# One gather in 64 moved from GpSimd to single-row transfers of SyncE in a five-layer graph network

## The diff under test

In the passes SAGE0, SAGE1 and LINEAR GpSimd leaves out the last tile of each octet's last group. SyncE fetches the 128 rows of that tile instead: it reads the row numbers from SBUF into registers, 32 at a time, and issues a transfer of one row for each, into a buffer of its own, `side`; the first 64 at the octet's first group and the other 64 at its fifth, each time behind the refill of the index buffer. `side` is free again when TensorE has summed the octet's last group. At the start the 3,328 row numbers, one column of the source table per octet, are copied to a table in DRAM in transposed order, and from there 64 at a time to SBUF. TensorE takes the last tile's rows from `side`, and waits for the 128 transfers ahead of that group.

```diff
+BESIDE = (SAGE0, SAGE1, LINEAR)
...
+        sideI = sb("sideI", [1, P], I32)
+        side = sb("side", [P, HID])
...
+            def landed_by(self, k, r, turns):
+                of = [16 * UT * 2 - 16 * (r == 3 and pass_ in BESIDE) for pass_ in range(k + 1)]
+                return self.octet(of[k], NOCT * sum(of[:k]) + (0, 16 * UT, of[k])[turns])
...
+                def side_indices(half_, row):
+                    part = slice(half_ * (P // 2), (half_ + 1) * (P // 2))
+                    sp.dma_start(sideI[:, part], tab_side[row, part]).then_inc(side_index[half_], 16)
+
+                def beside(k, e, half_):
+                    table, width = {SAGE0: (tab_h0, C), SAGE1: (tab_h1, HID), LINEAR: (tab_h3, C)}[k]
+                    held(sp, sp_turns, (summed[1], Group(e.u, e.c - e.s + OCT - 1).pairs(NPAIR * k - 2)))
+                    held(sp, sp_turns, (side_index[half_], e.octet(16, 16 * (1 + NOCT * BESIDE.index(k)))))
+                    for p in range(half_ * (P // 2), (half_ + 1) * (P // 2), 32):
+                        _, rows_ = nc.values_load_multi_w_load_instructions(sideI[:, p:p + 32], engines=[sp.engine])
+                        for r, row in enumerate(rows_):
+                            sp.dma_start(side[p + r:p + r + 1, 0:width], table[bass.ds(row, 1), 0:width])\
+                                .then_inc(side_in[k][half_], 16)
+                    side_indices(half_, bass.ds(e.octet(1, 1), 1))
...
                             if s == 0:
                                 if not first:
                                     refill(k, e)
+                                if k in BESIDE:
+                                    beside(k, e, 0)
                                 if j is not None and early:
                                     early(j, B)
                             if s == 4:
                                 refill(k, e)
+                                if k in BESIDE:
+                                    beside(k, e, 1)
                                 if j is not None and late:
                                     late(j, B)
...
+                    if k:
+                        held(sp, sp_turns, (stored, stores(B, k, NCH)))
...
+                last_of = tab_src[:, 0:NG * UT].rearrange("p (q t) -> p q t", t=OCT * UT)[:, :, OCT * UT - 1]
+                sp.dma_start(tab_side[0:NOCT, :].rearrange("q p -> p q"), last_of).then_inc(side_stored, 16)
+                sp.dma_start(tab_side[NOCT:NOCT + 1, :].rearrange("q p -> p q"), last_of[:, 0:1]).then_inc(side_stored, 16)
                 spread_rows()
+                sp.wait_ge(side_stored, 32)
...
-                        for t in range(UT):
+                        for t in range(UT - (k in BESIDE and s == OCT - 1)):
                             column = (s % 4) * UT + t
                             gather(tab, ring[e.r][:, t, 0:width], ixS[s // 4][:, column:column + 1], landed[e.r])
...
+                    rows_ = lhs[:, u, 0:M] if last_rows is None or u < UT - 1 else last_rows[:, 0:M]
+                    last = mm(place[0:M, :], rows_, onehot[h][:, u, :], start=(u == 0), stop=(u == UT - 1))
...
+                    apart = k in BESIDE and e.s == OCT - 1
+                    if apart:
+                        held(pe, pe_turns, *((side_in[k][half_], e.octet(16 * P // 2, 16 * P // 2)) for half_ in range(2)))
+                    tile_sums(e.h, lhs, M, place, side if apart else None)
```

More of the change, by code:

```diff
@@ L105, in gnn_kernel @@
         tab_rel = nc.dram_tensor("tab_rel", (NRT * P, P), BF16, kind="Internal").ap()
+        tab_side = nc.dram_tensor("tab_side", (NOCT + 1, P), I32, kind="Internal").ap()
         tab_src = nc.dram_tensor("tab_src", (P, (NG + 4) * UT), I32, kind="Internal").ap()
@@ L300, in gnn_kernel @@
         attr_in = pair("attr_in")
+        side_stored, side_index = sem("side_stored"), pair("side_index")
+        side_in = {k: pair(f"side_in{k}") for k in BESIDE}
         onehot_ready, summed, added, msg_ready = pair("onehot_ready"), pair("summed"), pair("added"), pair("msg_ready")
@@ L459, in summed, with octet @@
                 return self.pairs(1 + NPAIR * k)
+            def octet(self, per, const):
+                return self.scaled(per, per * (self.c // OCT) + const)
+            def landed_by(self, k, r, turns):
+                of = [16 * UT * 2 - 16 * (r == 3 and pass_ in BESIDE) for pass_ in range(k + 1)]
+                return self.octet(of[k], NOCT * sum(of[:k]) + (0, 16 * UT, of[k])[turns])
             def landed(self, k):
-                return self.scaled(16 * UT * 2, 16 * UT * (self.c // 4 + 1 + NQUAD * k))
+                return self.landed_by(k, self.r, self.s // 4 + 1)
             def nth(self, const):
@@ L700, in refill @@
                     column = e.scaled(OCT * UT, (e.c + 4) * UT)
-                    done = e.scaled(16 * UT * 2, 16 * UT * ((e.c + 4) // OCT + e.c // OCT + NQUAD * k))
                     for r in range(4):
-                        held(sp, sp_turns, (landed[r], done))
+                        held(sp, sp_turns, (landed[r], e.landed_by(k, r, e.s // 4)))
                     sp.dma_start(ixS[half_][:, :], tab_src[:, bass.ds(column, 4 * UT)])\
@@ L760, in sorted_ @@
                     sp.dma_start(ixS[k][:, :], tab_src[:, k * 4 * UT:(k + 1) * 4 * UT]).then_inc(index_ready[k], 16)
+                last_of = tab_src[:, 0:NG * UT].rearrange("p (q t) -> p q t", t=OCT * UT)[:, :, OCT * UT - 1]
+                sp.dma_start(tab_side[0:NOCT, :].rearrange("q p -> p q"), last_of).then_inc(side_stored, 16)
+                sp.dma_start(tab_side[NOCT:NOCT + 1, :].rearrange("q p -> p q"), last_of[:, 0:1]).then_inc(side_stored, 16)
                 spread_rows()
+                sp.wait_ge(side_stored, 32)
+                for k in range(2):
+                    side_indices(k, slice(0, 1))
+                for k in range(2):
+                    sp.wait_ge(stored0[k], 16 * ((len(SPANS) + 1 - k) // 2))
                 edges(SAGE0, None, store_h1, None)
@@ L780, in sorted_ @@
                 sp.wait_ge(index_ready[0], 16 * (1 + NOCT * (GIN + 1)))
+                for k in range(2):
+                    sp.wait_ge(side_index[k], 16 * (1 + NOCT * len(BESIDE)))
             by_windows(sp, spread, sorted_)
@@ L1320, in attribute_product, with tile_sums @@
                 mm(edgeP, hreT[:, 0:P], webd[:, :]).then_inc(edge_ready, 1)
-            def tile_sums(h, lhs, M, place=None):
+            def tile_sums(h, lhs, M, place=None, last_rows=None):
                 place = sums[h] if place is None else place
                 for u in range(UT):
-                    last = mm(place[0:M, :], lhs[:, u, 0:M], onehot[h][:, u, :], start=(u == 0), stop=(u == UT - 1))
+                    rows_ = lhs[:, u, 0:M] if last_rows is None or u < UT - 1 else last_rows[:, 0:M]
+                    last = mm(place[0:M, :], rows_, onehot[h][:, u, :], start=(u == 0), stop=(u == UT - 1))
                 last.then_inc(summed[h], 1)
@@ L1416, in group_sums @@
                     held(pe, pe_turns, (onehot_ready[e.h], e.pairs(1 + NPAIR * k)), (added[e.h], e.summed(k)))
-                    tile_sums(e.h, lhs, M, place)
+                    apart = k in BESIDE and e.s == OCT - 1
+                    if apart:
+                        held(pe, pe_turns, *((side_in[k][half_], e.octet(16 * P // 2, 16 * P // 2)) for half_ in range(2)))
+                    tile_sums(e.h, lhs, M, place, side if apart else None)
                 def linear(k, M, pieces):
@@ L2104, in sorted_ @@
                     v.memset(t[:, :, C:C + 1], 1.0)
+                v.memset(side[:, C:C + 1], 1.0)
                 def window_start(e):
```

## The program it belongs to

```python
edge_index = jnp.stack([src, dst])
h = jnp.maximum(_layernorm(x, axis=-1), 0.0)
x = x + _L0_gnn_ref(h, edge_index, ...)     # two passes: agg = segment_sum(x[src], dst); mean @ W_l + b_l + x @ W_r
h = jnp.maximum(_layernorm(x, axis=-1), 0.0)
x = x + _L1_gnn_ref(h, edge_index, ...)     # sheaf: 4x4 orthogonal maps per edge, messages summed
h = jnp.maximum(_layernorm(x, axis=-1), 0.0)
x = x + _L2_gnn_ref(h, src, dst, ...)       # linear: y = [h[dst], h[src] - h[dst]] @ W.T + b, mean by dst
h = jnp.maximum(_layernorm(x, axis=-1), 0.0)
x = x + _L3_gnn_ref(h, edge_index, edge_attr_16, ...)  # GIN: relu(h[src] + attr @ W_edge.T), summed
return x
```

## Baseline

| | |
|---|---|
| time, median of 3 (lowest, highest) | 11134.86 us (11132.19, 11145.94) |
| profiled execution: its time, its span | 11140.36 us, 11138.5 us |
| busy: GpSimd, TensorE, VectorE, ScalarE | 71%, 55%, 41%, 19% |
| the chain that ended last | GpSimd 54%, issue 27%, VectorE 11%, TensorE 4% |
| gathers from tables of SAGE0, SAGE1, LINEAR, GIN into ringS (x3328) | 944 ns each, 1241.6 us idle before them, 1019.7 of it "issue" |
| DMA: mean busy share of the 16 engines in 130 to 2090 us | 0.14 |

### Profiler output for the unedited kernel

How to read it: one execution, slowest core, us unless ns; L and a number is a source line. 1 busy time by engine, 2 the same in 40 slices (tenths; PEclk the granted TensorE clock), 3 DMA queues, 4 the chain that set the end, 5 groups by cost and what they waited for, 6 DMA issues and landing times.

```text
span 11138.5 us, 126967 instructions
## 1 busy us (share of the span) xinstructions
PE 6088.4 (55%) x33212; PEld 5108.2 (46%) x33212; DVE 4531.9 (41%) x11012; ACT 2087.7 (19%) x5704; POOL 7871.8 (71%) x8331
## 2 busy tenths in 40 slices
PE   3555554545555555777777775344444445555555
PEld 3444444434444444666656664333333333333334
DVE  5444444313333334888888785122222222222222
ACT  1000000000000002666666663000000001111111
POOL 4777777677777775766666665777777767777775
PEclk8666666566666666877777776566565556556666
DMA  4111111112222221111111111111111111111111
GB/s 53 30 29 30 30 30 30 29 54 59 58 58 58 59 58 40 42 39 39 38 39 39 38 39 30 28 28 29 28 29 28 29 29 33 33 33 33 33 33 37
DMA packets 573210, 420.63 MB, mean 38 GB/s; under 512 B 399785, under 2 KB 439533, under 8 KB 572989
## 3 DMA queue, kind: packets, MB, share of 16 engines
q0 software_dynamic: 266240, 354.95, 13.9%
q1 hardware_dynamic: 293741, 60.29, 2.7%
q10 hardware_dynamic: 13008, 3.28, 0.2%
HBM read 386.36 MB, written 31.53 MB: 38 GB/s over the span
## 4 chain that ended last, share of the span: by engine, by line
POOL 54%; issue 27%; DVE 11%; PE 4%; ACT 2%; DVEq 2%; DMA 0%; POOLq 0%; ACTq 0%; SPq 0%
POOL ringS L807 28%; POOL dstI L807 14%; POOL srcI L807 13%; PE psA L1157 2%; DVE prod L1517 1%; DVE psB L1517 1%; DVE vecs L1517 1%; DVE vecA L1517 1%; DVEq L2106 1%; PE psB L1157 1%; DVE sc L1661 1%; DVE psA L1517 1%; DVE msg L1517 1%; PE psC L1157 1%; PE psD L1157 1%
## 5 line engine op out<-in xcount | busy, mean ns | idle before, releaser
L807 POOL DMA_INDIRECT ringS<-tab_h,ixS x3328 | 3142.5, 944 | 1241.6 <-issue 1019.7
L1157 PE MATMUL psA<-onehot,msg 128*64 128x128 f32 x6656 | 1435.0, 406 | 1148.9 <-DVE onehot L1517 822.3
L1517 DVE TENSOR_TENSOR acc<-acc,psA 64x128 f32 (+2 forms) x1040 | 293.8, 282 | 4237.4 <-PE psA L1157 4121.7
L1157 PE MATMUL psA<-onehot,ringS 128*65 128x128 f32 (+2 forms) x4992 | 1119.2, 416 | 1638.7 <-DMA ringS<-tab_h,ixS 905.9
L1157 PEld LDWEIGHTS psA<-onehot,msg 128*64 128x64 f32 x6656 | 1299.0, 218 | 1403.5 <-issue 1400.0
L807 POOL DMA_INDIRECT srcI<-tab_h,ixS x1664 | 1574.7, 946 | 507.1 <-issue 507.1
L807 POOL DMA_INDIRECT dstI<-tab_h,ixS x1664 | 1572.1, 945 | 507.1 <-issue 506.8
L1157 PEld LDWEIGHTS psA<-onehot,ringS 128*65 128x65 f32 (+2 forms) x4992 | 1028.4, 258 | 1707.1 <-issue 1706.9
L807 POOL DMA_INDIRECT ringS<-tab_sheaf,ixS x832 | 788.2, 947 | 490.8 <-issue 241.6
L1517 DVE TENSOR_TENSOR onehot<-psD,rel 128x1024 f32<-128x1024 f32 x832 | 1014.8, 1220 | 250.6 <-issue 250.6
L1157 PE MATMUL psA<-onehot,dstI 128*65 128x128 f32 (+2 forms) x2496 | 558.5, 416 | 788.3 <-DMA dstI<-tab_h,ixS 408.5
(11 more groups left out here) (249 smaller groups left out, 8200.6 us busy)
## 6 DMA issues: line engine op xcount, KB each, us to landing
ringS<-tab_h,ixS POOLq DMA_INDIRECT x3328
srcI<-tab_h,ixS POOLq DMA_INDIRECT x1664
dstI<-tab_h,ixS POOLq DMA_INDIRECT x1664
ringS<-tab_sheaf,ixS POOLq DMA_INDIRECT x832
attr<-in_edge_attr SPq DMA_DIRECT2D x207, 64.0 KB
srcI<-tab_sheaf,ixS POOLq DMA_INDIRECT x416
dstI<-tab_sheaf,ixS POOLq DMA_INDIRECT x416
tab_h<-srcI SPq DMA_DIRECT2D x25, 256.0 KB
```

The lines of the kernel that those rows point to most:

```text
L807: pool.indirect_dma_start(slot, None, table[:, :], bass.IndirectOffsetOnAxis(ap=index, axis=0))\
L1157: return nc.tensor.matmul(out_, lhsT, rhs, start=start, stop=stop)
L1517: return v.tensor_tensor(out_, a, b, op)
```

## Forecast, written ahead of the run

GpSimd's gathers, 1.25 us apart, were taken to bound the three edge passes. Removing 78 saves 97.5 us, less 2 to 3, perhaps 10 us of start-up work: net about -90 us, so 11,045 us, range 11,025 to 11,500.

## Measured

The edit saved 0.66% of the run time.

| | before | after |
|---|---|---|
| time, median | 11139.35 us (4 runs) | 11066.07 us (4 runs, 11063.91 to 11067.74) |
| ratio | | 0.9934, 95% interval 0.9917 to 0.9951 |
| span of the profiled execution | 11138.5 us | 11062.1 us |
| GpSimd, one gather, and start to start | 0.94 us, 1.25 us | 0.94 us, 1.25 us |
| gathers in a pass that was changed | 1,664 | 1,638 |

The kernel is faster by 73 us. The page after: the queue of instruction packets, the chain, and two of GpSimd's groups (count, busy us and mean ns, idle before them); the last line is the second group in the kernel before.

The account below looks back on a forecast made before the run.

Parts of the forecast that it names:

- The main cause: In the three edge passes, one gather less per octet removes 78 gathers at 1.25 us, 97.5 us.
- The bound: In the three edge passes GpSimd sets the pace, gathers 1.25 us apart, and stays the bound after the change.
- SyncE's price, the open step: SyncE's 128 one-row transfers per octet at 0.35 to 0.45 us need 45 to 60 us, fitting under 78.6 us.
- The case it feared: SyncE's register loads don't batch: 0.65 us a row, octet 89 us, about 11,880 us; chance of slower overall 0.33.
- TensorE's slack: TensorE's waits for gathered rows, 97.1 us on one ring in 20 octets, give at least 4.9 us slack per octet.
- The start: At start-up SyncE's transposed copy of 3,328 words adds 2 to 3 us of issue, perhaps 10 with the queue.
- -90 us: Whole kernel: the predicted net change, 97.5 us of gathers saved less the start-up work on SyncE.

## Afterwards

### Why the prediction was right

**The main cause.** GpSimd's gathers set the pace of the three passes, and 78 of them went: 78 x 1.249 = 97 us, of which 73 us were left in the kernel's time. Two runs show it from both sides. With SyncE's rows kept but all 64 gathers put back, the time was 11149 us, no better than the 11139 of before. With the 63 gathers but no rows at all it was 11063 us, where the change has 11066. So the gain goes with the gathers alone, and the rows cost nothing that can be measured. SAGE1 and LINEAR show it in the trace: they are shorter by 32.0 and 33.6 us, for 26 gathers of 1.249 us, 32.5 us.

**The bound.** The prediction took the 1.25 us between gathers, with a constant 0.30 us that waits for no engine, as GpSimd's own rate. After the change the rate was the same, 0.94 us and 0.30 us, with SyncE issuing 128 more transfers an octet. Right.

**SyncE's price, the open step.** The prediction put a row at 0.35 to 0.45 us and an octet at 45 to 60 us, from constant one-row transfers at 0.30 us, and took a register load to be shared by 32 numbers. Measured: 0.417 us a row, 2.1 us a load of 32 numbers, 61.8 us an octet of 78.5. Right in kind; the row within its range, the octet 1.8 us above. The case it feared, register loads that don't batch, 0.2 us for each number and so 0.65 us a row, did not come: a number took 0.066 us, a row with its number 0.48 us. That the margin is needed was shown by issuing every transfer twice: SyncE became the bound, the octet went to 111 us and the kernel to 13600 us.

**TensorE's slack, right by luck.** The prediction took TensorE's waits for one ring of gathered rows, at least 4.9 us an octet, as room for the 1.25 us that an octet was to become shorter. In SAGE0 the room was about 1.4 us. The list of waits from 400 to 2000 us has, before and after (us in total, times, longest):

```profile
PE psA L1157 <- DVE onehot L1517: 601.0, 127, 6.3
...
PE psA L1157 <- DMA ringS<-tab_h,ixS: 97.1, 17, 6.1
PE psA L1157 <- DMA dstI<-tab_h,ixS: 74.3, 14, 6.0
PE psA L1157 <- DMA srcI<-tab_h,ixS: 14.9, 3, 5.1
```

```profile
PE psA L1204 <- DVE onehot L1568: 779.7, 163, 6.5
```

Of the 186.3 us of waits for rings none is left after, but those for VectorE's one-hot matrix grew by 178.7 us: the sum, 787 and 780 us, hardly moved. Each wait is put down to what came last, and right behind the rows came the matrix. What TensorE and VectorE need by themselves shows in SAGE0 after the change, where the rows lie ready: TensorE's first product of two octets, 19 octets apart, and GpSimd's first gather of the same two.

```profile
519.47 3.41 PE L1204 MATMUL psA<-onehot,ringS 128*65 128x128 f32 x16 [5.01 <-DVE onehot L1568]
...
2011.07 3.42 PE L1204 MATMUL psA<-onehot,ringS 128*65 128x128 f32 x16 [5.01 <-DVE onehot L1568]
```

```profile
502.36 0.94 POOL L854 DMA_INDIRECT ringS<-tab_h,ixS  x1 [0.30 <-issue]
...
1997.50 0.94 POOL L854 DMA_INDIRECT ringS<-tab_h,ixS  x1 [0.30 <-issue]
```

TensorE takes 1491.60 / 19 = 78.5 us an octet and GpSimd 1495.14 / 19 = 78.7, where 64 gathers had taken 64 x 1.249 = 79.9 us. Without SyncE's rows the octets in which TensorE waited for no ring took 78.5 us too, so the rows don't set it. SAGE0 has thus come within 0.2 us an octet of its next bound, and the chain that ended last now runs through TensorE and VectorE there, which raised their share in it from 15% to 29%; a second gather less would gain hardly anything in this pass (an estimate from these figures, no run shows it). In LINEAR the waits for rings stayed, 920 us before and 881 after, and in SAGE1 199 of 283 us are left: there is more room there.

**The start, sized too small.** The prediction gave the transposed copy 2 to 3 us of issue, perhaps 10 with the queue behind it; its -90 us leave 7.5 for it. It was 4.0 us of issue and 7.0 us that the next store waited longer, 11.0 us in all, and on the chain to the first sums. The issue was sized by weight loads of 4,096 words at 2.2 us each. The large copy of 3,328 words took only 0.69 us; it was what came behind it that paid, 3.32 us for a copy of 128 words and 8.75 us in place of 1.70 for the first store, while the DMA engines were full. With the copies moved behind the stores of the start-up, 7.0 us came back in the trace and the kernel took 11059 us.

**What was not seen: SHEAF.** A pass that the change does not touch took 2,452.0 us in place of 2,442.2. In the other kernels with 63 gathers it took 2,450.6 (no rows), 2,448.8 (copies later) and 2,451.5 us (rows twice); with the rows and 64 gathers, 2,442.5. So in these six profiles it goes with the number of gathers in the passes ahead of it and not with SyncE's rows; the granted clock, 0.78 in SHEAF in all six, does not explain it. Why is open; no run was made for it. One profile of each kernel is thin ground for 0.4% of a pass.

Together: -98.8 us in the three passes, +11.0 at the start, +9.8 in SHEAF and +1.5 between the passes and at the end are -76.5 us between the two profiled executions (-73.3 between the medians), of a forecast of -90. Of the 13.5 us between, SHEAF is 9.8 and the start 3.5; the rest cancels.

### What to carry to other kernels

Where one engine's issue rate sets the pace and another issuing engine stands idle, moving a small part of the work is worth the pieces removed, here 98.8 us in three passes for 97 us of gathers, if the second engine's work for a period, waits and buffer turn-around counted, stays under the first one's period; beyond that the excess is paid in every period, as 13600 us with doubled transfers shows. Ask, too, how long the engines that use the result need for a period when nothing is late: a wait put down to one cause is not room, since the next cause may stand right behind it (78.5 us against 78.7 in SAGE0). Work out the second engine's price from its own instructions (load, address, issue), not from bytes. And look at what the move adds once, at the start: a small transposed copy ahead of stores that others wait for gave back a ninth of the gain.

### What the runs showed of the hardware

A register load of 32 numbers from SBUF took 2.1 us on SyncE, 0.066 us a number, where one number with its check and a wait had stood for about 1.0 us before, 0.44 us of it the load. The Trainium skill, "Runtime: NRT & Kernel Launch", section "Instruction fetch mechanics", gives about 200 ns for each register even in bulk, for loads from HBM; no run here loads from there, and for SBUF the measured 66 ns decides. By its figure SyncE's octet would have been 128 x (0.417 + 0.2) = 79 us, an estimate, with no room under 78.5.

A one-row transfer whose address comes from a register kept SyncE 0.417 us, of which 0.228 us is the transfer's issue and 0.066 us two register instructions; a second transfer with the same row number cost only 0.32 us. SyncE's stream of small transfers did not slow GpSimd's gathers: one took 943 to 948 ns in every profile with the rows, 946 without them, and 944 to 946 before the change. The longer program of SyncE (554 instruction packets in place of 185) cost nothing that shows, since the kernel without the rows, with 187 packets, was not measurably faster.

The time to issue a copy is not its price: the transposed copies of 3,328 and 128 single words took 0.69 and 3.32 us of SyncE, and behind them the 16 DMA engines, which GpSimd's gathers use too, were full for some 14 us (mean busy share 1.14 from 97 to 111 us, 0.25 before the change). With the copies moved behind the stores the share from 97 to 111 us was 0.27, and it was 1.05 from 126 to 133 us instead.
